# Writing a transformer stage out pair by pair instead of in loops

## What was changed

The helper that ran the pairs in loops now calls pair() once for each of the 64 pairs, with g as a Python integer, on TensorE, VectorE and ScalarE; GpSimd's loops are unrolled in the same way. SyncE's loop over layers stays.

```diff
-        def stream(eng, pair):
-            def in_register(g):
-                return eng.snap(eng.to_reg(g), min_val=1, max_val=TOTAL - 1)
-            pair(0, 0, "start", 0, embed=True)
-            pair(0, 1, "early", 1, embed=True)
-            with eng.Fori(1, PAIRS // 2 - 1) as r:
-                pair(0, r * 2, "", 0, embed=True)
-                pair(0, r * 2 + 1, "", 1, embed=True)
-            pair(0, PAIRS - 2, "", 0)
-            pair(0, PAIRS - 1, "last", 1)
-            with eng.Fori(1, L - 1) as layer:
-                pair(layer, in_register(layer * PAIRS), "first", 0)
-                pair(layer, in_register(layer * PAIRS + 1), "second", 1)
-                with eng.Fori(1, PAIRS // 2 - 1) as r:
-                    pair(layer, in_register(layer * PAIRS + r * 2), "", 0)
-                    pair(layer, in_register(layer * PAIRS + r * 2 + 1), "", 1)
-                pair(layer, in_register(layer * PAIRS + PAIRS - 2), "", 0)
-                pair(layer, in_register(layer * PAIRS + PAIRS - 1), "last", 1)
-            pair(L - 1, TOTAL - PAIRS, "first", 0)
-            pair(L - 1, TOTAL - PAIRS + 1, "second", 1)
-            with eng.Fori(1, PAIRS // 2 - 1) as r:
-                pair(L - 1, in_register(r * 2 + (TOTAL - PAIRS)), "", 0)
-                pair(L - 1, in_register(r * 2 + (TOTAL - PAIRS + 1)), "", 1)
-            pair(L - 1, TOTAL - 2, "", 0)
-            pair(L - 1, TOTAL - 1, "end", 1)
+        def stream(pair):
+            places = {0: "start", 1: "early", TOTAL - 1: "end"}
+            for layer in range(1, L):
+                places.update({layer * PAIRS - 1: "last", layer * PAIRS: "first", layer * PAIRS + 1: "second"})
+            for g in range(TOTAL):
+                pair(g // PAIRS, g, places.get(g, ""), g % 2, embed=g < PAIRS - 2)
...
-            pair(0, False, True)
-            with gp.Fori(1, PAIRS - 3) as g:
-                pair(g, True, True)
-            with gp.Fori(PAIRS - 3, TOTAL) as g:
-                pair(g, True, False)
+            for g in range(TOTAL):
+                pair(g, g > 0, g < PAIRS - 3)
...
-            stream(pe, pair)
+            stream(pair)
```

More of the change, by code:

```diff
@@ L880, in pair @@
                         split_rest(layer, "o", hi_o, split_o)
-            stream(dve, pair)
+            stream(pair)
             g = TOTAL - 1
@@ L990, in pair @@
                         make_hi("o", hi_o)
-            stream(act, pair)
+            stream(pair)
             g = TOTAL - 1
```

## What the kernel has to compute

```python
h = emb[x] + pos[:s][None]
def layer(h, p):                                  # scanned over L = 4 layers
    q = (h @ wq + bq_).reshape(b, s, H, K).transpose(0, 2, 1, 3)      # H = 8, K = 64
    k = (h @ wk + bk_).reshape(b, s, H, K).transpose(0, 2, 1, 3)
    v = (h @ wv + bv_).reshape(b, s, H, K).transpose(0, 2, 1, 3)
    scores = jnp.einsum('bhqk,bhsk->bhqs', q, k) * scale
    scores = jnp.where(causal, -jnp.inf, scores)
    attn = jax.nn.softmax(scores, axis=-1)
    o = jnp.einsum('bhqs,bhsk->bhqk', attn, v).transpose(0, 2, 1, 3).reshape(b, s, H * K)
    h = h + (o @ wo + bo_)
    ff = jax.nn.relu(h @ w1 + b1_) @ w2 + b2_
    return (h + ff, None)
```

## Where the time went without the edit

| What | Value |
|---|---|
| time, median of 3 runs | 3259.35 us (3258.82 to 3260.16) |
| the profiled execution: its time, its span | 3257.87 us, 3256.0 us |
| TensorE busy | 2998.5 us, 92% |
| VectorE, ScalarE, GpSimd busy | 2235.6, 2022.4, 1723.6 us |
| mean granted clock of TensorE | 0.976 |
| instructions recorded | 71727 |
| instruction transfers, two queues | 63 packets, 1.03 MB; 144 packets, 1.18 MB |

### One profiled run, no edit

One profiled execution on the slowest core, in us unless ns is written; L12 is line 12 of the kernel. 1 busy time (PEld: TensorE's weight loads), 2 busy tenths in 40 slices (PEclk: granted clock), 3 DMA queues, 4 the chain that ended last, 5 costly groups with the idle time before them and its releaser, 6 DMA issues. The chain is left out here.

```text
span 3256.0 us, 71727 instructions
## 1 busy us (share of the span) xinstructions
PE 2998.5 (92%) x19816; PEld 2287.2 (70%) x19816; DVE 2235.6 (69%) x7381; ACT 2022.4 (62%) x6255; POOL 1723.6 (53%) x2842
## 2 busy tenths in 40 slices
PE   5888898999999999999999999999997578799999
PEld 4666666777777777777777777777774223599998
DVE  5777777788777777877777887787775565533333
ACT  4666666777766776776776777777774332344443
POOL 5776777766666666666666666676672231000000
PEclk9999999999999999999999999999999799899999
DMA  2000000000000000000000000000000000000000
GB/s 55 8 7 7 7 6 6 3 1 21 1 1 1 1 1 2 21 1 1 1 1 1 1 2 1 0 0 0 0 1 4 0 0 26 4 9 8 10 10 13
DMA packets 23039, 19.51 MB, mean 6 GB/s; under 512 B 3768, under 2 KB 19760, under 8 KB 22832
## 3 DMA queue, kind: packets, MB, share of 16 engines
q1 hardware_dynamic: 20784, 13.10, 1.4%
q0 software_dynamic: 2048, 4.20, 0.8%
HBM read 13.09 MB, written 4.19 MB: 5 GB/s over the span
## 5 line engine op out<-in xcount | busy, mean ns | idle before, releaser
L461 POOL TENSOR_SCALAR lay_probs<-lay_probs,lay_inverse 128x256 f32<-128x256 f32 (+1 forms) x2048 | 893.2, 457 | 729.2 <-DVE lay_inverse L729 716.2
L915 ACT ACTIVATE lay_probs<-lay_probs,lay_least 128x256 f32<-128x256 f32 (+1 forms) x2048 | 903.7, 442 | 503.8 <-DVE lay_least L720 502.7
L720 DVE CUSTOM_DVE_ANT_0 lay_probs<-lay_ps_unit,lay_mask 128x256 f32<-128x256 f32 (+1 forms) x2048 | 590.8, 353 | 102.0 <-PE lay_ps_unit L527 59.7
L734 DVE COPY lay_probsT<-lay_ps_unit 128x512 f32<-128x512 f32 x512 | 350.6, 685 | 194.8 <-PE lay_ps_unit L552 193.2
L527 PEld LDWEIGHTS lay_ps_unit<-lay_K,lay_Q 64*128 64x128 f32 x4096 | 337.0, 187 | 146.3 <-issue 83.0
L527 PE MATMUL lay_ps_unit<-lay_K,lay_Q 64*128 64x256 f32 (+1 forms) x4096 | 411.4, 339 | 28.6 <-DVE lay_probsT L734 25.0
L915 ACT ACTIVATION_READ_ACCUMULATOR lay_probs<-lay_probs,lay_least 128x1 f32 x2048 | 382.6, 187 | 0.0
L451 POOL TENSOR_TENSOR lay_hidden_lo<-lay_hidden,lay_hidden_hi 128x512 fp32r<-128x512 f32 x256 | 324.3, 1287 | 32.2 <-ACT lay_hidden_hi L908 32.2
L1923 DVE SCALAR_TENSOR_TENSOR exp_total<-exp_ps_y,exp_route_now,exp_total 128x128 f32<-128x128 f32 x512 | 144.1, 344 | 272.0 <-PE exp_ps_y L1839 272.0
L427 POOL TENSOR_TENSOR lay_O_lo<-lay_O,lay_O_hi 128x512 fp32r<-128x512 f32 x256 | 330.4, 1290 | 0.7 <-ACT lay_O_hi L937 0.7
L1886 ACT ACTIVATE exp_hidden<-exp_ps_hidden,exp_b_col 128x512 f32<-128x512 f32 x256 | 176.1, 688 | 244.0 <-PE exp_ps_hidden L1829 244.0
(11 more groups left out here) (289 smaller groups left out, 6568.0 us busy)
## 6 DMA issues: line engine op xcount, KB each, us to landing
out<-exp_total SPq DMA_DIRECT2D x16, 256.0 KB, 2.3
first_raw<-in_L_tok_W SPq DMA_DIRECT2D x8, 256.0 KB, 5.1
first_raw_q<-in_L_tok_Wq SPq DMA_DIRECT2D x4, 256.0 KB, 2.7
first_raw_k<-in_L_tok_Wk SPq DMA_DIRECT2D x4, 256.0 KB, 2.9
first_raw_v<-in_L_tok_Wv SPq DMA_DIRECT2D x4, 256.0 KB, 3.8
first_raw_o<-in_L_tok_Wo SPq DMA_DIRECT2D x4, 256.0 KB, 4.5
all_expert_w<-in_L_ffn_w SPq DMA_DIRECT2D x1, 1024.0 KB, 5.5
all_expert_w<-in_L_ffn_w SPq DMA_DIRECT2D x8, 128.0 KB, 4.8
```

The source lines that it names most:

```text
L461: gp.tensor_scalar(probs[k % 2][:, a:b], probs[k % 2][:, a:b], inverse[k % 2][:, q:q + 1], 1.0, ALU.mult, ALU.mult)\
L720: dve.tensor_tensor_reduce(out=probs[k % 2][:, a:b], in0=unit_ps[k % 2][h][:, own:own + width], in1=mask[:, 2 * P - width:2 * P], scale=SC ...
L734: dve.tensor_copy(probsT[k % 2][:, 0:4 * P], unit_ps[k % 2][0][:, :]).then_inc(turned_out[0], 1)
L915: act.activation(own, own, ACT.Exp, bias=least[k % 2][:, q:q + 1], scale=-1.0, accum_out=sums[k % 2][:, q:q + 1]).then_inc(exped, 1)
```

## On the chip

The kernel now needs 2.8% less time.

The changed kernel takes 3168.63 us (median of 4 runs, 3165.59 to 3173.11) against 3259.69 us before; the ratio is 0.9722, with a 95% interval of 0.9705 to 0.9739. The profiled execution took 3168.74 us, its span is 3166.9 us. So 91 us are gone, where 70 were forecast.

A forecast was written before the change was run, and what follows sets the result against it. TensorE was taken as the limit, with only its idle or low-clock time to win: 45 us of stalls, 7 at the layer loop and 18 in layer 0, together 70, so 3259 - 70 = 3189 us, 8 in 10 between 3150 and 3215.

The forecast's parts named there:

- TensorE as the limit, and only idle time or low clock to be won: Layers stage: TensorE, undisturbed, is busy 39.83 of 40 us, so only its idle or low-clock time can be won.
- Ten stalls of 2.9 us idle and 1.6 us of low clock, 45 us: Inner loops of layers 1 and 2: about one stall per iteration, ten counted, 45 us to be won back.
- the jump back, with its instruction fetch and register work: Top of inner-loop iterations: taken as why VectorE's mask operation comes late and TensorE waits 2.98 us at the first transposes.
- The jump back of the layer loop, 7 us: Layer loop's jump back: a TensorE stretch with 36.32 us busy and clock 0.91, to give 7 us.
- Layer 0's pairs with gathers, 18 us: Layer 0's embedding pairs: VectorE's late issue (12.4 us), TensorE's 8.6 us transpose waits and the clock give 18 us back.
- The idle time put down to GpSimd's gathers: Layer 0's embedding pairs: the rest of the idle time is GpSimd's gather work and stays; no size given.
- the pairs of layer 0 that are already written out with constants run at the same pace: Layer 0's written-out pairs: as fast as the last layer's undisturbed inner loop, so straight code can be fed in time.
- The strongest way to the other side: All 64 pairs: one 4.5 us fetch stall each costs 288 us against some 80, about 3460 us; slower 0.05.

The follow-up runs named there:

- the shifted kernel: Kernel before, all loops kept, with 62 more wait instructions in VectorE's program ahead of its loops: 3223.88 us, ratio 0.9902.

## Review

### Why the forecast had the right mechanism and one term too few

The main cause of the measured 91 us is VectorE waiting for its own instructions at the top of its loops, which made TensorE stand idle and then run at the lower clock. This is called a stall here. The stage handles 64 pairs of sequences, 16 in each layer, two to an iteration of the loops before; ten stalls, one at each jump back of the inner loops of layers 1 and 2, cost 45 us. With VectorE's program alone written out the kernel took 3181.4 us, 78 us less than before; with every loop kept and VectorE's code moved on by 62 instructions it took 3223.9 us, and the stalls moved from layers 0, 1 and 2 to the last layer. The second cause is that VectorE no longer works with the number of the pair in a register. With straight code and the pair numbers put back into registers on TensorE, VectorE and ScalarE the kernel took 3192.2 us, 24 us more than the changed kernel, and VectorE ran 164 instructions for a pair in place of 122. That VectorE is the engine that counts is shown by an undisturbed pair (one of the last layer, without a stall), below. Whether the amounts of its waits count, or the pair's place in the residual stream, which is worked out from the same register, was not separated.

Point by point:

- TensorE as the limit, and only idle time or low clock to be won. Right: in the last layer it was busy 39.83 of 40 us, and the gain is in TensorE's idle and slow time.
- Ten stalls of 2.9 us idle and 1.6 us of low clock, 45 us. Right in cause and size, for the late operation at the top of VectorE's loop: the ten slow pairs of layers 1 and 2 had been 45 us over their neighbours, and in the changed kernel none is left. Taking it for "the jump back, with its instruction fetch and register work" was too wide, though. The register work is a cost of every pair and not of the top of the loop. And a jump as such costs nothing that shows: the last layer's inner loop jumped just as often without a stall, and with all loops kept and VectorE's code moved an undisturbed pair took 35.23 us, as with straight code and registers (35.21 us). What counts is whether the code at the target still has to be fetched.
- The jump back of the layer loop, 7 us. Measured: pairs 31 to 33 took 117.9 us before and 109.4 us after, 8.5 us, of which 1.3 are the 0.42 us of each pair. For the most part this is not VectorE's: with VectorE alone written out the three pairs still took 116.6 us, with TensorE alone written out 113.8 us.
- Layer 0's pairs with gathers, 18 us: VectorE late by issue five times, TensorE waiting 8.6 us at the transposes of gathered rows, and the clock that follows. Measured 18.4 us for the pairs 2 to 12, but not by that path, so the size is in part luck. Moving VectorE's code, with every loop kept, took the late operations away and gave 11.5 us there. In the changed kernel TensorE's waits at the transposes added up to 28 us as before; its waits ahead of the scores fell from 20.3 to 7.4 us. What gave the 7 us beyond the 11.5 was not separated. The idle time put down to GpSimd's gathers stayed (40.3 us for most of these pairs, where 34.9 is the undisturbed one); that the gathers cause it was not tried.
- The step that failed: "the pairs of layer 0 that are already written out with constants run at the same pace" as the last layer's loop, so that register work was priced at nothing. In layer 0 the pair of 35.3 us (number 13) was itself in a loop. The first one written out behind it (number 14) took 34.97 us even before. An undisturbed pair of the last layer took 35.31 us before and 34.89 us in the changed kernel: 0.42 us in some 45 pairs that nothing else disturbed are 19 us, nearly all of the 21 us that the sum was short. It comes from VectorE: straight code there alone gives 34.88 us, on TensorE alone 35.22. With it the waits of TensorE at the last transposes of a unit, for GpSimd's normalising, fell from 43 to 3 between 600 and 2300 us; GpSimd in turn waits for VectorE's reciprocal.
- The strongest way to the other side, a fetch stall in each written-out pair, did not come about. In 300 us of the last layer the changed kernel fetched 18 packets of 16 KB and 17 of 8 KB and TensorE stayed at 39.96 to 40.00 of 40 us, so these fetches ran ahead of the use of the code.

The Trainium skill's page "Runtime: NRT & Kernel Launch", section "Instruction fetch mechanics", says that a taken branch whose target is outside the window of held pages forces a fetch before execution goes on, and that running on is prefetched. The trace agrees with both: 2.50 and 1.00 us of idle VectorE at the jump, none in 64 straight pairs. The same section puts the window of the smaller engines at two pages of 16 KB. Here the packets of that queue have 8 KB, and the places of the stalling loops do not fit pages of 16 KB, as the next paragraph works out; the measured behaviour is finer than that figure.

How the place decides, as far as the runs go: where VectorE alone was written out, the trace has 128 of its instructions, in the mean, between one 8 KB packet and the next, so one takes 64 bytes. The body of an inner loop, two pairs with 328 instructions by the trace, is then about 21 KB, 2.6 packets long. Depending on its start it touches three such packets or four. The kernel before fetched five in each iteration of the bad loops, as many as the four and the next one ahead; the good loop fetched none. Counted in the trace, the body of layer 1's inner loop begins 923 instructions behind that of layer 0, and the last layer's 1849 behind it. With packets of 128 instructions there are starts for which the first two bodies touch four packets and the last one three, and for which a shift by 62 turns all three round. With pages of 256 instructions, two of them held, no start makes the first two loops overrun and not the last. Where in a packet the code begins is not recorded, so the packets of 8 KB are a reading that fits and not one that is shown. That four packets are what is held, three and one ahead, fits all the loops in both placements, but the limit itself was not measured.

### What to carry to other kernels

In these runs a loop on the engine that feeds the bottleneck cost nothing by its jump while no code had to be fetched for it, and about 4.5 us per iteration when it had; the sign is an idle time by "issue" at the top, and instruction packets that come once per iteration. Look at both before writing out a whole stage: writing out the one engine that is late gave 78 of 91 us, and merely moving its code gave 35, although the instructions that moved it delayed the first pair by 8.5 us. Where an engine stands on a chain between others, numbers known when the program is built saved it 0.3 to 0.4 us per pair here. No row of long waits shows this; it is seen by comparing the period of undisturbed iterations.

### What the runs showed of the hardware

- A wait on a semaphore long since reached took VectorE about 0.1 us: the 62 added instructions made 6.56 us.
- A loop can fetch more than straight code: with VectorE written out the 8 KB queue had 101 packets in place of 144.
- TensorE's code for a pair is about 33 KB (18 packets of 16 KB in 300 us, 8.6 pairs), so its loop body of two pairs is some 66 KB; the loops before ran without one packet of that queue between 900 and 1200 us. So TensorE held at least 66 KB of code, where VectorE fetched its 21 KB anew in the bad loops.
- An idle time of 2.93 us on TensorE was followed by 0.50 of the clock and matmul groups of 0.63 in place of 0.38 us. In the shifted kernel an idle time of 1.78 us was followed by a granted clock of 0.68 over the next 3.3 us, and one of 1.66 us by 1.00: at this length the lower level came in one case and not in the other.
